# Language-model block on one core: reordered front, norm copy on GpSimd, more output adds on VectorE, idle matmuls on TensorE

### Which function is being tuned?

```python
low = A.T[x];  h = einsum('bsr,dr->bsd', low, B) * 2
n = layernorm(h)
q, k, v = split(n @ Wqk.T + bqk), n @ Wv.T + bv        # 8 heads of 16
h = h + (softmax(q k^T) / sqrt(128) @ v) @ Wo.T + bo
n = layernorm(h)
Wg, Wu, Wd = q * s[:, :, None] for gate, up, down       # groups of 128
h = h + (silu(n @ Wg.T) * (n @ Wu.T)) @ Wd.T            # inner width 3584
```

### What does the change do?

Four things are done together.

- Front: GpSimd gathers 8 tiles, does the first power, and then gathers the rest; TensorE transposes the first rows ahead of the projection of the weights and does the Gram matmuls of block 0 within it; VectorE puts the maximum of the scales, the splitting of M and the scale powers elsewhere. The stacks of the unscaled rows (stacks 4 and 5, used in the norm stage) and the scale table's transposed part move into head slots 0 and 1, and the load of k of block 0 is issued by ScalarE instead of SyncE.
- Idle matmuls (`warm`) of the bfloat16 identity, 128 columns each, whose result nobody reads: 36 at the start, 12 ahead of the transposes of the first rows, 64 ahead of the heads.
- Norm stage: `xs` is (x - mean) * rstd on GpSimd instead of a scale and shift on ScalarE, and the separate product of mean and rstd goes. The 16 tiles are written out in full instead of partly in a hardware loop.
- Tail: VectorE adds 14 of the 32 half tiles straight from PSUM, instead of 8; GpSimd adds 18 instead of 24, each after a copy by ScalarE.

```diff
@@ -276,15 +274,9 @@
...
-        def tiles(eng, slot, head, lag):
-            turns = (NT - head) // TB
-            for s in range(head):
-                slot(s, s, 0)
-            with eng.Fori(0, turns) as i:
-                for r in range(head, head + TB):
-                    slot(i * TB + r, r, i)
-            for s in range(head + turns * TB, NT + lag):
+        def tiles(slot, lag):
+            for s in range(NT + lag):
...
@@ -344,10 +336,21 @@
...
         def dve_tile(x):
-            return x >= 16 and x % 2 == 1
+            if x < 16:
+                return x % 4 == 3
+            return x % 2 == 1 or x >= 28
...
             return sum(dve_tile(y) for y in range(x))
+        def load_stack(eng, i, h0, h1, signal):
+            b, x = i // 2, i % 2
+            eng.wait_ge(qk_out[i % 2], 16 * (b + 1))
+            dst = (qT, kT)[x][:, b * H + h0:b * H + h1, :]
+            for r, j in enumerate(((0, 0, 0, 1, 1, 2), (0, 1, 2, 0, 1, 0))[x]):
+                eng.dma_start(dst[r * E:(r + 1) * E], qkd[b, x, j].rearrange("(h e) s -> e h s", h=H)[:, h0:h1, :])\
+                    .then_inc(signal, 16)
...
@@ -386,25 +389,15 @@
...
-            def load_stack(i, h0, h1, signal):
-                b, x = i // 2, i % 2
-                sp.wait_ge(qk_out[i % 2], 16 * (b + 1))
-                dst = (qT, kT)[x][:, b * H + h0:b * H + h1, :]
-                for r, j in enumerate(((0, 0, 0, 1, 1, 2), (0, 1, 2, 0, 1, 0))[x]):
-                    sp.dma_start(dst[r * E:(r + 1) * E], qkd[b, x, j].rearrange("(h e) s -> e h s", h=H)[:, h0:h1, :])\
-                        .then_inc(signal, 16)
...
+            load_stack(sp, 0, 0, 4, qk_in[0])
...
-                load_stack(i, 0, 4, qk_in[0])
-            for i in range(2):
-                load_stack(i, 4, 8, qk_in0b)
+                load_stack(sp, i, 4, 8, qk_in0b)
...
-                load_stack(i, 0, H, qk_in[1])
+                load_stack(sp, i, 0, H, qk_in[1])
...
@@ -486,14 +479,13 @@
...
             pool.wait_ge(ids_in, 16)
-            gather(0, 10)
+            gather(0, 8)
             rstd1(0)
-            gather(10, 14)
+            gather(8, NT)
             rstd1(1)
-            gather(14, NT)
+            rstd1(2)
             low_part(2)
             low_part(3)
-            rstd1(2)
             rstd1(3)
...
@@ -567,9 +559,14 @@
...
                         .then_inc(rstd2_made, 1)
+                    n = i * TB + (r - 2)
+                    if r >= 4:
+                        pool.wait_ge(xsT_ps, s * 2 - 6)
                     pool.wait_ge(rstd2_made, s - 1)
-                    pool.tensor_tensor(nmr2[:, t:t + 1], nmean2[:, t:t + 1], rs2[:, t:t + 1], ALU.mult)\
-                        .then_inc(shift2_made, 1)
+                    pool.wait_ge(h_made, s - 1)
+                    stand(pool)
+                    pool.tensor_scalar(xs[:, r % 2, :], hres[:, n, :], nmean2[:, t:t + 1], rs2[:, t:t + 1],
+                                       ALU.add, ALU.mult).then_inc(xs_made, 1)
...
@@ -624,6 +621,7 @@
...
+            load_stack(act, 1, 0, 4, qk_in[0])
...
@@ -632,13 +630,6 @@
...
-            copy_stack(4, lowTs0, 0, 2 * S, 4)
-            copy_stack(5, lowTs0, 2 * S, 2 * S, 5)
-            act.wait_ge(dsT_ps, 1)
-            act.wait_ge(spow_step, 9)
-            act.activation(tab[:, :, 2 * KD:3 * KD].rearrange("p t h -> p h t"),
-                           bank(3)[:, 0:KD * IT].rearrange("p (h t) -> p h t", h=KD), ACT.Copy,
-                           scale=spow[:, 7:8].bitcast(F32)).then_inc(dtab_made, 1)
...
@@ -668,6 +659,15 @@
...
+                if u == 0:
+                    act.wait_ge(dsT_ps, 1)
+                    act.wait_ge(spow_step, 9)
+                    act.activation(tab[:, :, 2 * KD:3 * KD].rearrange("p t h -> p h t"),
+                                   bank(5)[:, 0:KD * IT].rearrange("p (h t) -> p h t", h=KD), ACT.Copy,
+                                   scale=spow[:, 7:8].bitcast(F32)).then_inc(dtab_made, 1)
+                    copy_stack(4, lowTs0, 0, 2 * S, 4)
+                elif u == 1:
+                    copy_stack(5, lowTs0, 2 * S, 2 * S, 5)
...
@@ -712,18 +712,8 @@
...
-                if tile_live(r, 2):
-                    t, n = (r - 2) % TB, i * TB + (r - 2)
-                    if r >= 4:
-                        act.wait_ge(xsT_ps, s * 2 - 6)
-                    act.wait_ge(shift2_made, s - 1)
-                    act.wait_ge(h_made, s - 1)
-                    stand(act)
-                    act.activation(xs[:, r % 2, :], hres[:, n, :], ACT.Identity, scale=rs2[:, t:t + 1],
-                                   bias=nmr2[:, t:t + 1]).then_inc(xs_made, 1)
-            tiles(act, norm_slot, 5, 4)
+            tiles(norm_slot, 4)
...
@@ -787,14 +777,6 @@
...
-            dve.wait_ge(sall_in, 32)
-            dve.memset(smax[:, :], 0.0).then_inc(smax_made, 1)
-            dve.wait_ge(smax_made, 1)
-            for m in range(2):
-                x = dve.tensor_reduce(smax[:, m:m + 1], gs[:, :, m, :], AX.XY, ALU.max, apply_absolute_value=True)
-            x.then_inc(smax_made, 1)
...
@@ -854,25 +836,33 @@
...
             def values(b, k):
+                if b == 0:
+                    dve.wait_ge(Bs_in, 16 * TERMS)
                 dve.wait_ge(qkv_ps, b * 3 + 3)
...
             var1(0)
+            dve.wait_ge(sall_in, 32)
+            dve.memset(smax[:, :], 0.0).then_inc(smax_made, 1)
+            dve.wait_ge(smax_made, 1)
+            for m in range(2):
+                x = dve.tensor_reduce(smax[:, m:m + 1], gs[:, :, m, :], AX.XY, ALU.max, apply_absolute_value=True)
+            x.then_inc(smax_made, 1)
+            scaled_stack(0)
             split_M()
-            dve.wait_ge(smaxT_ps, 1)
-            dve.reduce_max(smax[0:2, 2:3], bank(3)[0:2, 256:256 + P], AX.X).then_inc(smaxT_step, 1)
-            dve.wait_ge(smaxT_step, 1)
-            dve.tensor_copy(smaxT[:, :], smax[0:2, 2:3].broadcast_to([2, P])).then_inc(smaxT_step, 1)
-            scaled_stack(0)
-            var1(1)
-            dve.wait_ge(Bs_in, 16 * TERMS)
             residue(0, 2)
...
             values(0, 0)
+            var1(1)
+            dve.wait_ge(smaxT_ps, 1)
+            dve.reduce_max(smax[0:2, 2:3], bank(3)[0:2, 256:256 + P], AX.X).then_inc(smaxT_step, 1)
+            dve.wait_ge(smaxT_step, 1)
+            dve.tensor_copy(smaxT[:, :], smax[0:2, 2:3].broadcast_to([2, P])).then_inc(smaxT_step, 1)
             scaled_stack(1)
+            var1(2)
             dve.wait_ge(sall_ps, 1)
...
@@ -894,16 +884,12 @@
...
-            var1(2)
             residue(2, 2)
...
             scaled_stack(3)
-            for f in range(2):
-                dve.wait_ge(lstackT_ps, 2 * f + 2)
-                low_stack(low[:, :, :], f * 2 * TB, 2 * TB)
...
@@ -972,6 +958,9 @@
...
+                if u < 2:
+                    dve.wait_ge(lstackT_ps, 2 * u + 2)
+                    low_stack(low[:, :, :], u * 2 * TB, 2 * TB)
...
@@ -1058,16 +1047,20 @@
...
                         down_add(s - 1, r - 1, q)
+                    if r == CELLS + 1:
+                        out_add(q)
                 for q in range(14):
...
                         down_add(s, r, q)
+                    if r == CELLS:
+                        out_add(q)
                     if r == CELLS + 1 and q < KD:
...
             def out_add(x):
-                if x == 17:
-                    dve.wait_ge(hkeep_in, 16 * NT)
                 if dve_tile(x):
+                    if dve_tiles(x) == 0:
+                        dve.wait_ge(hkeep_in, 16 * NT)
                     t, j = tail_tile(x)
...
@@ -1082,6 +1075,12 @@
...
+            def warm(n, k):
+                for _ in range(n):
+                    pe.matmul(bank(k)[:, 0:P], identb[:, :], identb[:, :], start=True, stop=True)
+            warm(36, 0)
...
@@ -1115,20 +1114,15 @@
...
             i.then_inc(M_ps, 1)
+            warm(12, 0)
+            transpose_low(0)
             pe.wait_ge(wqkv_in, 16)
...
                 if k == KD // 2:
-                    transpose_low(0)
+                    pe.wait_ge(M_made, 1)
+                    gram(0)
                 i = pe.matmul(bank(7)[0:KS, 0:MC], Bc[:, k, :, :], wqkv[:, k, :], start=(k == 0), stop=(k == KD - 1))
             i.then_inc(qkv_M_ps, 1)
-            pe.wait_ge(M_made, 1)
-            gram(0)
-            pe.wait_ge(sall_in, 32)
-            for k in range(KD):
-                i = pe.transpose(bank(3)[:, k * IT:(k + 1) * IT], ds_ld[:, k * P:(k + 1) * P], identf[0:IT, 0:IT])
-            i.then_inc(dsT_ps, 1)
-            pe.wait_ge(smax_made, 2)
-            pe.transpose(bank(3)[0:2, 256:256 + P], smax[:, 0:2], identf[:, :]).then_inc(smaxT_ps, 1)
...
@@ -1142,21 +1136,23 @@
...
             transpose_low(1)
-            gram(1)
-            pe.wait_ge(smaxT_step, 2)
-            pe.matmul(bank(3)[:, 256 + P:258 + P], smaxT[:, :], identf[0:2, 0:2], start=True, stop=True)\
-                .then_inc(sall_ps, 1)
```

(39 more changed lines are left out.)

### What does the profiler show before the change?

How to read it: one execution, slowest core, us unless ns; L and a number is a source line. 1 busy time by engine, 2 the same in 40 slices (tenths; PEclk the granted TensorE clock), 3 DMA queues, 4 the chain that set the end, 5 groups by cost and what they waited for, 6 DMA issues and landing times.

```text
span 1462.2 us, 20821 instructions
## 1 busy us (share of the span) xinstructions
PE 1391.8 (95%) x6571; PEld 631.5 (43%) x6571; DVE 973.3 (67%) x1456; ACT 1098.8 (75%) x1197; POOL 373.0 (26%) x493
## 2 busy tenths in 40 slices
PE   5698888899999999999999999999999999999997
PEld 3233244344444444444444444444444444444445
DVE  6677557166676667666766677666766676667766
ACT  2477858777877787778777877787777877787773
POOL 6311011121222122212222222212221222122218
PEclk7589999899999999999999999999999999999998
DMA  4570023201110111111100111011101111112136
GB/s 119 118 132 1 1 87 130 87 30 44 43 44 14 43 43 43 34 38 43 43 30 28 43 43 43 29 43 43 43 14 43 43 43 32 40 43 79 80 115 231
DMA packets 35826, 82.02 MB, mean 56 GB/s; under 512 B 6018, under 2 KB 16579, under 8 KB 35792
## 3 DMA queue, kind: packets, MB, share of 16 engines
q1 hardware_dynamic: 35280, 81.45, 17.8%
q0 software_dynamic: 512, 0.13, 0.1%
HBM read 61.37 MB, written 19.92 MB: 56 GB/s over the span
## 4 chain that ended last, share of the span: by engine, by line
PE 87%; ACT 6%; POOL 3%; DVE 2%; issue 2%; DMA 0%; ACTq 0%; POOLq 0%; SPq 0%; DVEq 0%
PE banks L1337 26%; PE banks L1338 26%; PE banks L1324 26%; PE banks L1217 2%; PE banks L1198 2%; PE banks L1187 1%; ACT sums L723 1%; PE banks L1280 1%; POOL wreg L589 1%; ACT xT L668 1%; ACT hres L713 1%; POOL xT L589 1%; ACT hres L665 1%; PE banks L1229 1%; POOL sums L589 1%
## 5 line engine op out<-in xcount | busy, mean ns | idle before, releaser
L1038 DVE SCALAR_TENSOR_TENSOR hres<-banks,cur,hres 128x512 f32<-128x512 f32 x864 | 630.6, 748 | 320.8 <-PE banks L1324 319.7
L1337 PE MATMUL banks<-xT,wreg 128*128 128x512 f16 x1792 | 680.9, 380 | 3.7 <-DVE xT L992 1.4
L1338 PE MATMUL banks<-xT,wreg 128*128 128x512 f16 x1792 | 680.6, 380 | 0.0
L683 ACT ACTIVATE banks<-banks,cur 128x1024 f32<-128x1024 f32 x392 | 426.6, 1088 | 160.0 <-PE banks L1338 159.4
L1324 PE MATMUL banks<-zT,wreg 128*128 128x512 f16 x1792 | 533.8, 380 | 0.0
L686 ACT ACTIVATE banks<-banks,cur 128x1024 f32<-128x1024 f32 x392 | 426.6, 1088 | 80.0 <-PE banks L1338 79.6
L1337 PEld LDWEIGHTS banks<-xT,wreg 128*128 128x128 f16 x1792 | 175.2, 98 | 228.5 <-DVE sums L1054 9.9
L1324 PEld LDWEIGHTS banks<-zT,wreg 128*128 128x128 f16 x1792 | 175.5, 98 | 206.5
L1338 PEld LDWEIGHTS banks<-xT,wreg 128*128 128x128 f16 x1792 | 175.6, 98 | 205.8 <-issue 1.5
L537 POOL CAST zT<-sums 128x512 f16<-128x512 f32 x112 | 68.5, 612 | 723.7 <-DVE sums L1054 723.7
L539 POOL TENSOR_TENSOR zT<-sums,zT 128x512 f16<-128x512 f32 x112 | 129.7, 1158 | 9.0
(11 more groups left out here) (151 smaller groups left out, 618.9 us busy)
## 6 DMA issues: line engine op xcount, KB each, us to landing
qst<-gu_q SPq DMA_DIRECT2D x56, 512.0 KB, 3.3
qst<-dn_q SPq DMA_DIRECT2D x28, 512.0 KB, 4.5
hkeep<-hres SPq DMA_DIRECT2D x16, 512.0 KB, 2.6
xT<-qkd SPq DMA_DIRECT2D x36, 128.0 KB, 5.7
xT<-hkeep SPq DMA_DIRECT2D x8, 512.0 KB, 7.5
out<-xT SPq DMA_DIRECT2D x16, 256.0 KB, 3.2
qkd<-hres SPq DMA_DIRECT2D x8, 384.0 KB, 3.0
wreg<-hkeep SPq DMA_DIRECT2D x5, 512.0 KB, 7.0
```

Of the source, the lines that this page charges most:

```text
L683: act.activation(bank(0, 2), bank(0, 2), ACT.Copy, scale=cur[:, a, k:k + 1])\
L1038: dve.scalar_tensor_tensor(out=av, in0=ps, scalar=sc, in1=av, op0=ALU.mult, op1=ALU.add)\
L1337: pe.matmul(bank(2 * m + h), w, xT[:, 2 * p + h, k, 0, :], start=(k == 0), stop=False, skip_group_check=k > 0)
L1338: pe.matmul(bank(2 * m + h), w, xT[:, 2 * p + h, k, 1, :], start=False, stop=True, skip_group_check=k > 0)\
```

### How fast was the old version?

| what | value |
|---|---|
| time, median of 3 runs | 1464.92 us (1462.63 to 1465.28) |
| the profiled execution's own time | 1464.16 us |
| its span | 1462.2 us, mean granted clock of TensorE 0.97 |
| busy share of the span | PE 95%, PEld 43%, DVE 67%, ACT 75%, POOL 26% |
| first scores of the heads start | 50.63 us |
| pace of a head at granted clock 0.50 (starts of the chain's L1187 pieces 61.48, 65.94) | 4.46 us |
| pace of a head at clock 1.00 (starts of the chain's L1217 pieces 91.37, 95.01) | 3.64 us |
| norm stage | about 190 to 263.6 us; hres copies start 214.51, 218.56, 222.60, 226.66 |
| first matmul of the cells | 263.63 us |
| the tail's adds on GpSimd (L589), by the chain | 5 in 6.19 us from 1427.35 us; 3 in 3.71 us from 1433.55 us |
| last add of the tail ends, span ends | 1456.93 us, 1462.2 us |

### What did the forecast say?

TensorE is busy for 95% of the span, but the change acts on three stages where something else sets the end. Norm stage 7, tail 4 and front 4 us sum to 15 us, so 1450 us, range 1443 to 1457.

### What happened to the run time?

Faster: a run takes 1.1% less time than it did.

The changed kernel takes 1447.77 us (1445.18 to 1448.32) against 1464.76 us for the kernel before, the medians of four runs each, a ratio of 0.9885 with a 95% interval of 0.9871 to 0.9898: 17.0 us faster. A second set of runs of the same kernel gave 0.9897 (0.9880 to 0.9915).

What follows compares the result with a forecast made beforehand.

Steps and rivals of the forecast that it cites:

- 7 us for the norm stage: Norm stage: moving the normed copy to GpSimd saves some 0.45 us a tile over 16 tiles, with the loop's turns gone.
- 4 us for the tail: Tail: six fewer GpSimd adds would give 7.4 us, but TensorE and VectorE then end near 1451 to 1453 us.
- 4 us for the front with its idle matmuls: Front: heads start earlier and run at full clock, less the idle matmuls and VectorE's work in the first two slots.
- the cycle to go from one copy on VectorE to the next: Norm stage: the tile's cycle, 4.04 us, was taken to run between VectorE's copies and contain TensorE's wait for ScalarE.
- the 0.49 us of idle time in front of the eight transposes: Norm stage: TensorE's wait for ScalarE's normed copy, expected to go, saving some 0.45 us a tile.
- 3.6 us, for VectorE's low parts: Norm stage: after the change TensorE's own 3.3 us and VectorE's two low parts bound the tile at about 3.6 us.
- 1.1 to 2.3 us: Norm stage: estimated time of GpSimd's normed copy, from a cast of 1024 columns and a two-input operation on 512.
- the case against: Norm stage: GpSimd's copy costs 4.6 us plus 0.54 us power, losing 18 us, kernel 1475 us; chance of slower 0.03.
- GpSimd would stop being the limit and VectorE would become it: Tail: with six fewer GpSimd adds, TensorE's transposes and down products and VectorE's adds end near 1451 to 1453 us.
- a price of 3.4 to 6.8 us: Front: the 64 idle matmuls take this back from the earlier start; full clock cuts a head from 4.46 to 3.64 us.
- the heads start some 7 us earlier: Front: moving two stacks and the table behind the start, and scaling block 0 earlier, brings the heads forward by this.
- 5 us of work for VectorE in each of the first two head slots: First heads: VectorE's load with the moved stacks, set against a head's 3.64 us at full clock.

### Why the prediction came true in its total and not in its terms

The measured 1447.8 us lies near the forecast 1450 us and in the range of 1443 to 1457 us. Three terms had been added up, 7 us for the norm stage, 4 us for the tail and 4 us for the front with its idle matmuls. The norm stage brought twice its term, the tail about its term and the front nothing that can be seen. That the total came out near is in part luck: two errors of opposite sign nearly cancelled.

**Main cause, the norm stage: forecast 7 us, measured 14.6 us.** With the norm stage's part alone (normed copy on GpSimd, 16 tiles written out) the kernel took 1449.5 us instead of 1464.1 us. With only the tiles written out and the copy left on ScalarE it took 1460.7 us, so by the medians 11.2 us are the move to GpSimd and 3.4 us the loop; in the stretch from the first copy of a tile to the first matmul of the cells the profiles have 67.8 us before, 65.8 us with the tiles written out and 53.8 us with both, which is 12.0 and 2.0 us. The prediction was right that the normed copy on ScalarE held up TensorE. It had the path wrong. It took the cycle to go from one copy on VectorE to the next, and the 0.49 us of idle time in front of the eight transposes as what could be won in it. In the chain that ended last, the tile before went through ScalarE's copies and TensorE's eight transposes alone: copy of the tile (1.03 us), normed copy (1.13 us), 0.13 us to the transposes, the transposes (1.10 us until they end), and 0.66 us from there to the next copy of a tile, in which ScalarE ends its copies of the transposed tile. So the whole normed copy was on the path, not 0.49 us of it. Taking it out leaves, as an estimate, some 2.7 us of the 3.87 us that this round took without the loop (3.87 less 1.13 and 0.04 us to the transposes); that is less than TensorE's own work, and TensorE became the limit at 3.14 us a tile, where it is busy without a gap. The prediction knew of some 3.3 us of TensorE's work in a tile and still stopped at 3.6 us, for VectorE's low parts, which were not on the path before or after.

GpSimd's copy took 1.20 us, in the forecast 1.1 to 2.3 us and far from the 4.6 us of the case against. With the power ahead of it, that is 1.9 us in a tile of 3.14 us, and neither is on the path. The Trainium skill, "GPSIMD Engine Reference", section "4.1 Engine selection", says that GpSimd runs at about line rate with one input and at about half of VectorE's speed with two. The trace agrees: 1,024 columns with one tensor input took 1.20 us, as long as VectorE's row maximum over 1,024 columns (1.22 us), and the tail's add of 512 columns took 1.24 us on GpSimd and 0.69 us on VectorE, there from PSUM.

**The tail: forecast 4 us, measured 5.5 us by the medians and 4.4 us by the profiles.** Adding the tail's part (14 instead of 8 output adds on VectorE) to the kernel with the norm stage's part took it from 1449.5 to 1444.0 us; the intervals of the two overlap, so no miss of size is shown. The forecast that GpSimd would stop being the limit and VectorE would become it was right: the chain that ended last now goes through TensorE until 1424.98 us and then through VectorE's down adds and output adds, where it ran through GpSimd's adds of 1.24 us. The forecast counted VectorE's adds at 0.75 and 0.69 us each, which is what one takes by itself; back to back they overlap and come every 0.66 and 0.60 us.

**The front: forecast a gain of 4 us, measured none.** With the front of before and the new norm stage and tail the kernel took 1444.0 us, at a ratio of 0.9868 (0.9852 to 0.9885) against 0.9885 and 0.9897 of the changed kernel in its two sets of runs: 2.5 to 4.2 us less than the changed kernel, with intervals that overlap. Two steps failed.

First, the idle matmuls were counted as a price of 3.4 to 6.8 us that the clock pays back in part. They took 5.2 us, and the heads waited 4.2 us for them: the fourth stack was copied at 46.98 us and the first scores ran at 51.14 us. The raised clock was gone at 56 us: 1.00 from 50 to 56 us and 0.50 from there, after TensorE had 0.86 us of work in 4 us. It served the scores of one head. Without all 112 idle matmuls the kernel took 1442.4 us instead of 1448.4 us in the same set of runs, ratios 0.9853 (0.9836 to 0.9871) and 0.9897 (0.9880 to 0.9915), so they are a net cost; how much of it is the 64 ahead of the heads and how much the first 48 stays open.

Second, "the heads start some 7 us earlier" did not come, and the earlier start that did come was spent again. Without the 64 idle matmuls the first scores started at 46.3 us, 4.4 us earlier than before, and in the profile without any idle matmuls at 48.9 us, 1.8 us earlier. Block 0 was scaled no earlier: TensorE now waits until 12.12 us for the gathered rows, ahead of the weights' projection, which used to start at 8.93 us, so the Gram matmuls start at 16.63 us as against 16.51 us and the power on GpSimd at 18.70 as against 18.58 us. The moved stacks then take the start back. The prediction had 5 us of work for VectorE in each of the first two head slots, and the sum did not charge it in full: in the changed kernel the two took 5.4 and 6.7 us, before 3.6 and 4.3 us. Without the 64 idle matmuls, at a clock of 0.50 like before, the row maximum of head 3 started at 64.4 us as against 64.8 us, so 0.4 us was left of the 4.4 us. Whether the reordered front by itself gains anything stays open.

**The chances.** Faster by over 0.2% was given 0.94 and came. The strongest case against, a GpSimd copy too slow for the tile, is refuted by the 1.20 us.

### What carries over to other kernels?

Read from the chain that ended last which instructions set the pace of a repeated stage, and size the removal of one of them by its whole length on that chain, down to the work of the engine that will be busiest then. The idle time printed in front of one instruction on another engine is not that size: here it was 0.49 us, and the copy's share of the path was over 1.1 us. Idle matmuls ahead of slots that another engine sets were a delay on the chain here, since TensorE had little work behind them and the raised clock was gone before it could serve. Work that is moved from ahead of a stage into it must be charged there in full. A total that comes out right is no proof of its terms: only runs with one part each showed that the norm stage gave twice its forecast and the front none of its own.

### What did the runs show of the hardware that was not expected?

- A pass of GpSimd over 128x1024 float32 with two per-partition scalars (add, then multiply) took 1.20 us, a little less than ScalarE's 1.25 us for the scaled and shifted copy of the same tile, and VectorE's bn_stats beside it took as long as before (1.30 us against 1.29 us).
- A cast of 128x64 float32 to bfloat16 on VectorE took 1.62 us beside GpSimd's 1.75 us memset of 1,920 columns, in both kernels and in the two without idle matmuls ahead of the heads, and 0.19 to 0.20 us in other places. It stood on the way to the last stack. That the memset is the cause is argued from this pairing; no run took it away.
- A tile of the norm stage took 4.04 us inside a hardware loop and 3.87 us written out, in the same trace of the kernel before and with all 16 written out: 0.17 us a tile for the same instructions.
